# A two-layer decoder on one core: register queries of four units in one job, class rows over two DMA queues, the recurrence's last product on POOL, late loads as jobs

## The chip, the core and the metric

The kernel runs on one core of a Trainium2 chip. The metric is the device time of one execution in microseconds (us); three runs of the kernel before are shown. PE is TensorE, DVE VectorE, ACT ScalarE, POOL GpSimd, SP SyncE. Each engine takes its instructions in order, and an instruction that waits for a semaphore holds all that stand behind it on its engine.

## The reference

Two sequences of 256 tokens with 128 features go through six blocks, each with a layernorm ahead and a residual. A: self-attention, 16 heads of 8. X: cross-attention to a context of 512 tokens, 8 heads of 64. F: self-attention in which every token has one of two classes. D: a gated delta-rule recurrence over the tokens. Y: cross-attention, 16 heads of 64. E: a ternary-weight feed-forward with Gelu and layernorm. The parts that the change touches:

```python
# F: classes from a similarity to a fixed query, scaled over both sequences
sim = (qg_n[None, None] * q_n).sum(-1).mean(-1)
sim = (sim - sim.min()) / (sim.max() - sim.min())
pos = sim > 0.9
reg_out = (x_pos[:, :REG] + x_neg[:, :REG]) * 0.5      # REG = 5 first tokens, both classes
tok_out = jnp.where(pos[:, :, None, None], x_pos[:, REG:], x_neg[:, REG:])
# D: per token
state = state * (1.0 - bb * kk) + bb * (vt[..., :, None] * kt[..., None, :])
out_t = jnp.einsum('bhij,bhj->bhi', state, qt)
# E
h = layernorm(gelu(x @ absmean(W_fc).T)); y = h @ absmean(W_proj).T
```

## The kernel before

Attention is cut into 40 units: A 0 to 7, X 8 to 15, F 16 to 23, Y 24 to 39, one sequence's units after the other's (four per sequence in A, X and F, eight in Y). A and F units ("small") hold four heads and 256 keys, X and Y units ("wide") two heads and 512 keys. Of a unit PE makes the projections (`kq`, or `k` and `q`), the raw scores whose row maxima DVE takes (`max`), the transposition of these maxima (`turn`), the scores again with the maxima taken off (`sc`), the products with the values (`pv`), and the denominators (`den` for wide units, from sums that POOL makes; `zt` for small ones). ACT makes the exponentials, SP sends the row of maxima into the operand of the scores by DMA (`rows`, line 416 or 414) and places halves of keys and queries (lines 426, 433, 436). DVE's `norm` (lines 1064 to 1079) divides. `out` (line 732) multiplies all units of a sequence by the output weights, and DVE adds the residual (line 1179). Layernorm is `ln1` (DVE statistics, ACT root) and `ln2`, followed by `xT`, the transposition.

The order of the jobs is written out by hand for each engine in `ORDERS` (line 80), one list for SP, POOL, PE, ACT and DVE. Most PE jobs write one of three banks of PSUM, `AUX`, in turn (`BANK`); a job waits until the job three before it in PE's list has been consumed (`free`, `consumed`). Two banks, `ACC`, hold products and denominators of even and odd units, so unit a's products wait for the norm of a-2.

Classes. `cq` projects a query, DVE makes the dots and sums, `cr` the roots, `cs` transposes the similarity of one sequence to a row, which DVE copies (line 1207). `cl` (`classes`, line 1081) takes minimum and maximum over both rows, scales, compares and makes four mask rows; SP sends them with eight DMAs (`class_rows`, line 438), all on one semaphore; PE's first F scores wait for all eight (line 711). F's units of the first sequence follow.

Register queries. The first five tokens of F are attended by both classes. They are done a second time with the other class: per unit one `rs` (PE product of 20 query columns, DVE maximum and scaling at lines 1214 and 1215, ACT exponential at line 969), then per sequence `rt` (eight transpositions), `rv`, `rz`, and `rm` merges.

Recurrence. For one sequence `dp`, `dn`, `dt` prepare; then eight steps: PE's `dj` spreads key, value and query of one index to a bank, DVE multiplies (line 1263), ACT adds 1 to the decay (line 996), DVE runs the scan over the tokens (line 1269) and multiplies the state by the queries out of the bank (line 1272), POOL adds the term to the sum (line 566). `do`, `dv1`, `dv2`, `dy`, `dw` finish the block.

Loads. SP issues all 33 loads at the start (lines 448 to 473), before its jobs. POOL splits the weights of F, D and Y into halves after them (lines 518 to 533).

E. `tg` and `tw` make ternary weights, `tt` turns them, `eh` is product and Gelu of half a sequence (line 1012; ACT loads the function table again when Gelu and the logarithm or exponential alternate), `ev1` and `ev2` the layernorm, `et` the transposition, `eo` the output.

## Time and profile before

| | us |
|---|---|
| median of 3 runs | 433.93 |
| runs | 433.54, 433.93, 440.31 |
| profiled execution | 438.23 |
| its span, first to last instruction | 436.4 |
| busy, share of the span: PE | 344.8, 79% |
| DVE | 316.4, 73% |
| ACT | 234.7, 54% |
| POOL | 135.3, 31% |
| mean granted clock of PE | 0.873 of full speed |

The profile is of one execution. Busy shares are means over stages with different limits, so what a change is worth has to be read from the stage it touches: which wait ends last there. The granted clock has two levels, 1.2 and 2.4 GHz; 1.00 is the upper one and 0.50 the lower.

### The profile page before, as it was taken

The numbers are of one execution on the slowest core, as the hardware profiler recorded it, in microseconds if no ns is written. First come the engines' busy times: TensorE is split into PE (matmuls) and PEld (weight loads), VectorE is DVE, ScalarE is ACT, GpSimd is POOL, SyncE is SP. The second block draws the span as 40 slices with busy tenths as digits, with TensorE's granted clock in tenths as the row PEclk, the third lists the DMA queues.
The fourth block names the chain that finished last, engine by engine and source line by source line (L and its number), as shares of the span: only waits on it lengthen the run. The fifth ranks groups of instructions, "written<-read, shape, count | busy, mean of one in ns | idle before, by whom it ended". The sixth has DMA issues, their size and how long they took to land.

```text
span 436.4 us, 7164 instructions
## 1 busy us (share of the span) xinstructions
PE 344.8 (79%) x2396; PEld 180.5 (41%) x2396; DVE 316.4 (73%) x723; ACT 234.7 (54%) x488; POOL 135.3 (31%) x124
## 2 busy tenths in 40 slices
PE   2799888979989915999885565898999999977833
PEld 1334433534645501344442342344454654433612
DVE  5757787677776664579889898858988777569444
ACT  3435767657546710737772333456766566887241
POOL 3696000426328000000012212264544443526200
PEclk9857999999999975889986555799999999998875
DMA  7910022022110000000013001112122122200000
GB/s 200 268 20 2 1 50 50 12 55 58 37 38 2 0 1 3 2 2 3 0 45 103 0 0 25 38 41 63 44 52 58 45 48 57 53 20 0 2 12 12
DMA packets 23923, 16.62 MB, mean 38 GB/s; under 512 B 4896, under 2 KB 22736, under 8 KB 23888
## 3 DMA queue, kind: packets, MB, share of 16 engines
q1 hardware_dynamic: 23888, 16.17, 15.0%
q8 instruction: 20, 0.33, 0.3%
q14 instruction: 15, 0.12, 0.1%
HBM read 6.36 MB, written 0.26 MB: 15 GB/s over the span
## 4 chain that ended last, share of the span: by engine, by line
PE 47%; DVE 30%; ACT 7%; issue 6%; DMA 4%; SPq 4%; POOL 1%; ACTq 0%; DVEq 0%; POOLq 0%
PE ACC L627 7%; DVE maxima L1170 4%; PE AUX L716 4%; PE AUX L706 4%; PE AUX L575 4%; PE SC L603 3%; PE AUX L577 3%; PE AUX L576 3%; PE SC L604 3%; PE ACC L619 3%; DVE maxima L1172 3%; PE AUX L744 3%; DMA Q<-Ql 3%; PE AUX L723 2%; PE SC L597 2%
## 5 line engine op out<-in xcount | busy, mean ns | idle before, releaser
L873 ACT ACTIVATE Pr<-SC 128x512 f32<-128x512 f32 x160 | 89.8, 591 | 28.5 <-PE SC L604 16.0
L1170 DVE TENSOR_REDUCE maxima<-AUX 128x1 f32<-128x512 f32 x96 | 62.8, 685 | 16.6 <-PE AUX L706 16.4
L545 POOL TENSOR_TENSOR Psum<-Pr 128x512 f32<-128x512 f32 x24 | 31.6, 1315 | 111.6 <-ACT Pr L873 111.3
L627 PE MATMUL ACC<-Pr,V 128*64 128x256 f32 x384 | 58.2, 409 | 4.9 <-DVE zn L1079 2.7
L1172 DVE TENSOR_REDUCE maxima<-AUX 128x2 f32<-128x512 f32 x64 | 41.6, 682 | 15.0 <-PE AUX L716 14.5
L603 PE MATMUL SC<-Q,K 128*128 128x256 f16 x192 | 46.4, 274 | 1.4 <-DMA Q<-mrow 1.3
L604 PE MATMUL SC<-Q,K 65*128 65x256 f16 x192 | 46.4, 273 | 0.0
L706 PE MATMUL AUX<-K,Q 128*128 128x512 f16 x96 | 36.4, 401 | 8.0 <-DMA Q<-Ql 5.3
L716 PE MATMUL AUX<-Kr,Qr 97*128 97x256 f16 (+1 forms) x128 | 28.5, 328 | 13.7 <-DMA Qr<-R 10.5
L547 POOL TENSOR_TENSOR Psum<-Psum,Pr 128x512 f32<-128x512 f32 x24 | 31.1, 1296 | 22.8 <-ACT Pr L873 22.0
L627 PEld LDWEIGHTS ACC<-Pr,V 128*64 128x64 f32 x384 | 22.7, 139 | 28.5 <-issue 16.8
L938 ACT ACTIVATE mrow<-AUX 2x256 f16<-2x256 f32 (+1 forms) x40 | 14.7, 367 | 32.7 <-PE AUX L723 32.5
L548 POOL TENSOR_TENSOR Psum<-Psum,Pr 128x512 f32<-128x512 f32 x24 | 31.1, 1297 | 1.9
L922 ACT ACTIVATE K<-AUX 128x1024 f16<-128x1024 f32 x24 | 24.6, 1025 | 9.0 <-PE AUX L577 8.7
L560 POOL TENSOR_TENSOR R<-R,lng 128x256 f32<-128x256 f32 x1 | 0.7, 725 | 82.0 <-issue 82.0
L603 PEld LDWEIGHTS SC<-Q,K 128*128 128x128 f16 x192 | 18.8, 98 | 14.1 <-issue 10.6
L597 PE MATMUL SC<-Qr,Kr 97*128 97x512 f16 (+1 forms) x64 | 24.2, 419 | 0.0
L716 PEld LDWEIGHTS AUX<-Kr,Qr 97*128 97x128 f16 (+1 forms) x128 | 11.6, 110 | 29.8 <-issue 15.8
L1163 DVE TENSOR_TENSOR Kl<-AUX,K 128x512 f16<-128x512 f32 x24 | 16.4, 685 | 8.9 <-ACT K L922 8.9
L619 PE MATMUL ACC<-Pr,V 128*32 128x256 f32 x256 | 21.1, 406 | 0.9 <-ACT Pr L873 0.9
L927 ACT ACTIVATE V<-AUX 128x512 f32<-128x512 f32 x24 | 14.0, 592 | 13.0 <-PE AUX L577 12.8
L604 PEld LDWEIGHTS SC<-Q,K 65*128 65x128 f16 x192 | 18.8, 98 | 5.1
(339 smaller groups left out, 715.9 us busy)
## 6 DMA issues: line engine op xcount, KB each, us to landing
K<-K SPq DMA_DIRECT2D x48, 64.0 KB, 2.0
K<-Kl SPq DMA_DIRECT2D x48, 64.0 KB, 2.0
Q<-Q SPq DMA_DIRECT2D x24, 64.0 KB, 2.1
Q<-Ql SPq DMA_DIRECT2D x48, 32.0 KB, 1.9
csth<-in_const_dram SPq DMA_DIRECT2D x1, 532.0 KB, 5.8
zn<-in_c_Wq_dram SPq DMA_DIRECT2D x1, 512.0 KB, 8.3
wo_Y<-in_c_Wo_dram SPq DMA_DIRECT2D x1, 512.0 KB, 9.0
R<-in_ctx_dram SPq DMA_DIRECT2D x1, 384.0 KB, 4.2
```

The lines of the kernel that those rows point to most:

```text
L545: alone(nc.gpsimd.tensor_tensor(t, e[:, 0, :], e[:, 1, :], ALU.add), "sums_done")
L547: alone(nc.gpsimd.tensor_tensor(t, t, e[:, 0, :], ALU.add), "sums_done")
L597: last = mm(dst, Kr[0:n, b, u, k * P:(k + 1) * P], Qr[0:n, b, u % 3, 2 * half:2 * half + 2, :].rearrange("p j s -> p (j s)"), start=True, ...
L603: mm(dst[:, h * S:(h + 1) * S], K1[:, r, h, keys], Q12[:, r, h, :], start=True, stop=False)
L604: last = mm(dst[:, h * S:(h + 1) * S], K2[0:65, r, h, keys], Q12[0:65, r, 2 + h, :], start=False, stop=True)
L619: last = mm(ACC[32 * j:32 * j + 32, a % 2, 0:S], V8[:, 2 * b + k, 4 * u + j, :], Pr[:, c % 3, j * S:(j + 1) * S], start=(k == 0), stop=(k ...
L627: last = mm(ACC[64 * h:64 * h + 64, a % 2, 0:S], V[:, b * 4 + 2 * k + half, (2 * u + h) * 64:(2 * u + h + 1) * 64], Pr[:, c % 3, (2 * half ...
L706: last = mm(dst, Q12[:, r, e, rows], K1[:, r, e, :], start=True, stop=True)
L716: last = mm(dst[:, m * S:(m + 1) * S], Qr[0:n, b, u % 3, 2 * e + m, rows], Kr[0:n, b, u, :], start=True, stop=True)
L873: A(Pr[:, c % 3, half * 512:(half + 1) * 512], SC3[:, m % 3, :], ACT.Exp, scale=SCALE[p]).then_inc(sem("exp_done"), 1)
L1170: last = v.tensor_reduce(maxima[:, i % 2, t, m:m + 1], src, AX, ALU.max)
L1172: last = v.tensor_reduce(maxima[:, i % 2, t, 2 * m:2 * m + 2], src.rearrange("p (a s) -> p a s", a=2), AX, ALU.max)
```

## The change

- Register queries: the four `rs` jobs of a sequence become one; four products go to the four groups of 32 rows of one bank, and one maximum, one scaling and one exponential work on 128 rows. `rt` is two transpositions. The job waits for the sequence's last unit's projection. The query blocks have 8 columns in place of 5.
- Classes: each similarity row is copied and its minimum and maximum are taken from its bank at once; `cl` makes a threshold from them and compares unscaled values. The constants of the first five tokens are set earlier. SP sends the key rows and ACT the query rows, by sequence, with a semaphore for each sequence and kind.
- Recurrence: ACT copies the bank's queries to SBUF (`Qs`), POOL multiplies state and queries and adds. DVE keeps the first product and the scan; a scan waits for POOL's product of two steps before.
- Loads: those after the first eleven become five jobs (`ld`) in SP's order, after turns 1, 1, 2, 3 and 6.
- `out` for X and Y: the loop over units is the outer one, and only its last two units wait for their norms.
- `eh`: ACT does both Gelus of a sequence in the second job.
- All five orders are rewritten. Among the moves: unit 18's projection ahead of `out/1/1`; four value jobs `v/Y1` and `v8/2/1` between the last `cs` and the first F maxima; `k/24` behind `dn/0`; `rm`, `zt/23`, `out/2/1` and `ln1/3/1` between steps of the first recurrence; `tt/0`, `tw/1` five or more units earlier; `et/0`, `tt/1` behind `out/4/1`, and `eo/0` behind `eh/1/1`.

```diff
-NCH = R_QX + 16 * REG
+NQX = 8
+NCH = R_QX + 16 * NQX
...
     ("sp", """
+        turn/0/0 turn/1/0 ld/0/0 ld/0/1 turn/2/0 ld/0/2 turn/3/0 ld/0/3 k/8/0 turn/4/0 turn/5/0 k/9/0 turn/6/0 ld/0/4 q/8/0 turn/7/0
...
     ("pool", """
+        sc/15/01 sc/15/11 dn/0/0 ds/0/0 ds/0/1 ds/0/2 ds/0/3 ds/0/4 ds/0/5 ds/0/6 ds/0/7 dn/1/0 ds/1/0 ds/1/1 ds/1/2 ds/1/3 sc/24/01
+        sc/24/11 ds/1/4 ds/1/5 sc/25/01 sc/25/11 ds/1/6 ds/1/7 sc/26/01 sc/26/11 sc/27/01 sc/27/11 sc/28/01 sc/28/11 sc/29/01 sc/29/11
...
     ("pe", """
+        sc/15/00 pv/14/11 sc/15/01 sc/15/10 pv/15/00 sc/15/11 pv/15/01 den/14/0 pv/15/10 cs/0/0 v/Y0/2 pv/15/11 v/Y0/3 den/15/0 kq/18/0
+        out/1/1 v/Y0/4 v/Y0/5 v/Y0/6 xT/2/1 v8/2/0 v/Y0/7 cq/0/1 v/Y1/0 v/Y1/1 cs/0/1 v/Y1/2 v/Y1/3 v8/2/1 v/Y1/4 v/Y1/5 max/16/0
...
+        sc/39/01 pv/38/10 sc/39/10 sc/39/11 pv/38/11 pv/39/00 pv/39/01 den/38/0 pv/39/10 pv/39/11 den/39/0 out/4/1 tt/1/0 et/0/0 et/0/1
+        xT/5/1 eh/1/0 eh/1/1 eo/0/0 et/1/0 et/1/1 eo/1/0
...
     ("dve", """
+        dn/0/0 k/24/0 k/25/0 rz/1/0 dt/0/0 dj/0/0 dj/0/1 ds/0/0 dj/0/2 zt/22/0 ds/0/1 ds/0/2 dj/0/3 dj/0/4 res/2/1 ds/0/3 dj/0/5 zt/23/0
+        rm/1/0 k/26/0 ds/0/4 dj/0/6 ds/0/5 ds/0/6 dj/0/7 out/2/1 ln1/3/1 ds/0/7 ln2/3/1 xT/3/1 dv1/0/0 dv2/0/0 dp/1/0 dp/1/2 dn/1/0
+        dw/0/0 ln1/4/0 dt/1/0 ln2/4/0 dj/1/0 dj/1/1 ds/1/0 xT/4/0 dj/1/2 ds/1/1 ds/1/2 q/24/0 dj/1/3 dj/1/4 q/25/0 q/26/0 max/24/0
...
-            def class_rows():
-
-                sp.wait_ge(sem("cls_done"), 1)
-                for c, row in ((0, POSROW), (1, NEGROW)):
-                    for b in range(B):
+            def class_keys():
+
+                sp.wait_ge(sem("cls_done"), 2)
+                for b in range(B):
+                    for c, row in ((0, POSROW), (1, NEGROW)):
                         sp.dma_start(Kr[row:row + 1, b, :, :], cls_k[:, c, b, :].unsqueeze(1).to_broadcast([1, 4, S]))\
-                            .then_inc(sem("class_rows"), 16)
-                        sp.dma_start(Qr[row:row + 1, b, :, :, :].rearrange("p u j s -> p (u j) s"),
-                                     cls_q[:, c, b, :].unsqueeze(1).to_broadcast([1, 12, S])).then_inc(sem("class_rows"), 16)
+                            .then_inc(sem(f"class_rows_k{b}"), 16)
...
-                elif kind == "ds" and j >= 1:
-
+                elif kind == "ds":
+
+                    pool.wait_ge(sem("d_state"), 8 * i + j + 1)
                     consumed(pool, "dj", i, j)
-                    before = room(i, 2) if j == 1 else room(i, 7)
-                    alone(nc.gpsimd.tensor_tensor(room(i, 7), before, room(i, 2 + j % 2), ALU.add), "d_sum")
+                    alone(nc.gpsimd.tensor_tensor(room(i, 2 if j else 7), room(i, j % 2), Qs[:, j % 2, :], ALU.mult), "d_term")
+                    if j:
+                        alone(nc.gpsimd.tensor_tensor(room(i, 7), room(i, 7), room(i, 2), ALU.add), "d_sum")
...
-                        pe.wait_ge(sem("norm_done"), AT[p, j, n - 1] + 1)
-                        for t in range(2):
-                            for u in range(n):
+                        for u in range(n):
+                            if u >= n - 2:
+                                pe.wait_ge(sem("norm_done"), AT[p, j, u] + 1)
+                            for t in range(2):
...
+                    for u in range(4):
+                        last = mm(dst[32 * u:32 * u + 32, 0:S], Qx[0:ROWS, i, u, :, :].rearrange("p j r -> p (j r)"),
+                                  Kr[0:ROWS, i, u, :], start=True, stop=True, tile_position=(0, 32 * u))
...
+                elif kind == "cl":
+                    act.wait_ge(sem("cls_done"), 3)
+                    for b in range(B):
+                        for c, row in ((0, POSROW), (1, NEGROW)):
+                            act.dma_start(Qr[row:row + 1, b, :, :, :].rearrange("p u j s -> p (u j) s"),
+                                          cls_q[:, c, b, :].unsqueeze(1).to_broadcast([1, 12, S])).then_inc(sem(f"class_rows_q{b}"), 16)
...
                     A(kk, kk, ACT.Identity, bias=1.0).then_inc(sem("d_decay"), 1)
+                    if 8 * i + j >= 2:
+                        act.wait_ge(sem("d_term"), 8 * i + j - 1)
+                    free(A(Qs[:, j % 2, :], src[:, S:2 * S], ACT.Identity), job)
...
+                elif kind == "eh" and j == 1:
+                    for t in range(2):
+                        one = ("eh", i, t)
+                        act.wait_ge(sem("aux_ready"), BANK[one] + 1)
+                        free(A(hidden(i, t), bank(one), ACT.Gelu), one)
+                    nc.scalar.preload_act_table_set(LN_EXP)
...
+                then(v.tensor_tensor(ext[:, 4:5], ext[:, 0:1], ext[:, 2:3], ALU.min))
+                then(v.tensor_tensor(ext[:, 5:6], ext[:, 1:2], ext[:, 3:4], ALU.max))
+                then(v.tensor_scalar(ext[:, 6:7], ext[:, 5:6], ext[:, 4:5], 0.9, ALU.subtract, ALU.mult))
+                pos = cls_q[:, 0, :, REG:S]
+                then(v.tensor_scalar(pos, simrow[:, :, REG:S], ext[:, 4:5], ext[:, 6:7], ALU.subtract, ALU.is_gt))
+                v.tensor_scalar(cls_k[:, 0, :, REG:S], pos, BIG, -BIG, ALU.mult, ALU.add).then_inc(sem("cls_done"), 1)
+                v.tensor_scalar(cls_k[:, 1, :, REG:S], pos, -BIG, None, ALU.mult).then_inc(sem("cls_done"), 1)
+                v.tensor_scalar(cls_q[:, 1, :, REG:S], pos, -1.0, 1.0, ALU.mult, ALU.add).then_inc(sem("cls_done"), 1)
...
                 elif kind == "ds":
                     dve.wait_ge(sem("d_decay"), 8 * i + j + 1)
+                    if j >= 2:
+                        dve.wait_ge(sem("d_term"), 8 * i + j - 1)
                     at = room(i, 12, 2) if j % 2 == 0 else room(i, 8, 2)
-                    state = room(i, j % 2)
-                    then(v.tensor_tensor_scan(state, at[:, 0:S], at[:, S:2 * S], 0.0, ALU.mult, ALU.add))
-                    if j >= 2:
-                        dve.wait_ge(sem("d_sum"), 7 * i + max(1, j - 2))
-                    free(v.tensor_tensor(room(i, 2 + j % 2), state, bank(("dj", i, j))[:, S:2 * S], ALU.mult), ("dj", i, j))
+                    v.tensor_tensor_scan(room(i, j % 2), at[:, 0:S], at[:, S:2 * S], 0.0, ALU.mult, ALU.add).then_inc(sem("d_state"), 1)
```

## Rows read from the trace of the kernel before

**Rows 1.** Table by stretches: length, busy PE, PEld, DVE, ACT, POOL, granted clock, DMA.

```profile
160.00:170.00 10.00, 1.48 (x7) 0.84 (x8) 2.20 (x11) 0.00 (x0) 0.00 (x0) 0.50 0.02 4
170.00:176.00 6.00, 5.71 (x23) 1.93 (x22) 5.76 (x12) 1.44 (x3) 0.00 (x0) 0.50 0.00 0
240.00:250.00 10.00, 4.82 (x26) 3.41 (x27) 8.37 (x30) 2.59 (x10) 2.43 (x3) 0.50 0.00 0
280.00:390.00 110.00, 102.07 (x706) 54.15 (x703) 81.72 (x164) 72.35 (x137) 53.62 (x43) 1.00 0.20 48
380.00:400.00 20.00, 16.21 (x107) 8.00 (x104) 14.65 (x28) 16.89 (x29) 6.60 (x5) 0.91 0.09 21
```

**Rows 2.** Waits of PE: who for whom, total us, times, longest.

```profile
PE AUX L716 <- DMA Qr<-R: 10.5, 1, 10.5
```

**Rows 3.** Timeline of DVE, 152 to 161: start, us, then idle before it.

```profile
152.77 0.48 DVE L1145 SCALAR_TENSOR_TENSOR qn<-hi,cst,AUX 97x256 f16<-97x256 f16 x1 [0.88 <-ACT hi L914]
...
157.38 0.41 DVE L1207 COPY R<-AUX 1x256 f32<-1x256 f32 x1 [0.56 <-PE AUX L755]
...
157.89 1.25 DVE L1084 TENSOR_REDUCE ext<-R 1x1 f32<-1x502 f32 x2
...
160.11 0.41 DVE L1090 TENSOR_SCALAR R<-R 1x512 f16<-1x512 f32 x1
```

**Rows 4.** Chain that ended last, 161 to 169: start, us, what.

```profile
161.56 0.61 SPq L443
...
166.46 1.92 DMA Qr<-R
```

**Rows 5.** Groups by line and shape: count, busy, mean ns, idle before.

```profile
L566 POOL TENSOR_TENSOR R<-R 128x256 f32<-128x256 f32 x7 | 5.6, 797 | 14.4 <-DVE R L1272 14.2
...
L969 ACT ACTIVATE Preg<-AUX,mreg 20x256 f32<-20x256 f32 x8 | 3.7, 460 | 3.9 <-DVE mreg L1215 3.9
...
L1272 DVE TENSOR_TENSOR R<-R,AUX 128x256 f32<-128x256 f32 x8 | 3.4, 420 | 0.3
...
L1214 DVE TENSOR_REDUCE mreg<-AUX 20x1 f32<-20x256 f32 x8 | 3.3, 407 | 3.0 <-PE AUX L761 2.9
...
L1215 DVE TENSOR_SCALAR mreg<-mreg 20x1 f32<-20x1 f32 x8 | 1.1, 142 | 0.3
```

**Rows 6.** Timeline of DVE in the first recurrence.

```profile
230.69 0.68 DVE L1269 TENSOR_TENSOR_SCAN R<-R 128x256 f32<-128x256 f32 x1
...
235.65 0.90 DVE L1269 TENSOR_TENSOR_SCAN R<-R 128x256 f32<-128x256 f32 x1
...
246.02 0.60 DVE L1127 TENSOR_SCALAR xn<-x,mv,rstd 128x128 f32<-128x128 f32 x2
```

**Rows 7.** Timeline of POOL, first and last sums of the first recurrence.

```profile
232.96 0.72 POOL L566 TENSOR_TENSOR R<-R 128x256 f32<-128x256 f32 x1 [8.83 <-DVE R L1272]
...
242.32 1.78 POOL L566 TENSOR_TENSOR R<-R 128x256 f32<-128x256 f32 x2 [1.52 <-DVE R L1272]
```

**Rows 8.** Timeline of DVE in a wide unit's norm, beside POOL.

```profile
105.48 1.11 DVE L1079 SCALAR_TENSOR_TENSOR zn<-Zs,zn 128x256 f32<-128x256 f32 x1
```

**Rows 9.** Timeline of ACT, 378 to 394.6: first and last of seven table loads.

```profile
378.38 1.28 ACT L1012 ACT_TABLE_LOAD   x1
...
393.19 1.28 ACT L1014 ACT_TABLE_LOAD   x1
```

**Rows 10.** Timeline of PE at the end of Y.

```profile
404.23 1.98 PE L627 MATMUL ACC<-Pr,V 128*64 128x256 f32 x8 [1.96 <-DVE zn L1079]
...
409.01 0.60 PE L638 MATMUL ACC<-Psum,ones 128*64 128x256 f32 x4
...
412.01 3.81 PE L744 MATMUL AUX<-wo_Y,zn 128*128 128x128 f32 x32 [0.88 <-DVE zn L1079]
```

**Rows 11.** Timeline of SP, 25 to 45.

```profile
25.55 19.37 SPq L416 DMA_DIRECT2D Qr<-mrow  x4
```

**Rows 12.** DMA issues by line: KB each, us from issue to landing.

```profile
wo_Y<-in_c_Wo_dram SPq DMA_DIRECT2D x1, 512.0 KB, 9.0
```

More of the change, by code:

```diff
@@ L49, in constants @@
         half[0:96, R_BLK + j * S:R_BLK + (j + 1) * S] = ((p[0:96] % 32) // 8 == j)[:, None]
-    half[NEGROW, R_QX:R_QX + 16 * REG] = 1.0
+    half[NEGROW, R_QX:R_QX + 16 * NQX] = 1.0
     return c, half
@@ new lines @@
+        sc/31/01 sc/31/10 max/32/1 max/32/2 sc/31/11 max/32/3 pv/31/00 pv/31/01 pv/31/10 turn/32/0 tt/0/0 k/34/0 q/34/0 den/30/0
+        pv/31/11 den/31/0 max/33/0 sc/32/00 max/33/1 max/33/2 sc/32/01 sc/32/10 sc/32/11 max/33/3 q/35/0 out/4/0 turn/33/0 k/35/0
+        max/34/0 max/34/1 pv/32/00 pv/32/01 pv/32/10 pv/32/11 max/34/2 sc/33/00 sc/33/01 max/34/3 sc/33/10 sc/33/11 pv/33/00 pv/33/01
+        turn/34/0 q/36/0 k/36/0 pv/33/10 den/32/0 pv/33/11 max/35/0 max/35/1 sc/34/00 sc/34/01 max/35/2 sc/34/10 max/35/3 sc/34/11
@@ L312, in decoder @@
         R0 = sb("R0", [P, 17 * S])
+        Qs = sb("Qs", [P, 2, S])
         def room(b, i, n=1):
@@ L466, in _, with later @@
-            load(wdo[:], g["d_Wo"], "wo_in")
-            for p, n in (("X", "c0_bo"), ("F", "m_bo"), ("Y", "c1_bo")):
-                load(bias_out[p][:], bcast(g[n]), "vec_in")
-            load(qg[:], bcast(g["m_g"][0, 0, :]), "vec_in")
-            load(lng[:], bcast(g["d_lng"]), "vec_in")
-            load(lnb[:], bcast(g["d_lnb"]), "vec_in")
-            for b in range(B):
-                load(Qx[:, b].rearrange("p u j r -> p (u j r)"), ch[:, R_QX:R_QX + 16 * REG], "qx_in")
+            def later(group):
+                if group == 0:
+                    load(raw["m_Wqkv"], g["m_Wqkv"], "wm_in")
+                elif group == 1:
+                    for n in ("d_Wk", "d_Wq", "d_Wv", "d_Wg", "d_Wbeta"):
+                        load(raw[n], g[n], "wd_in")
+                elif group == 2:
+                    for n in ("c1_Wv", "c1_Wk", "c1_Wq"):
+                        load(raw[n], g[n], "wy_in")
+                elif group == 3:
+                    load(wo8["A"][:], g["a_Wo"], "wo_in")
+                    load(wo8["F"][:], g["m_Wo"], "wo_in")
+                    load(wo2["X"][:], g["c0_Wo"].rearrange("(u p) n -> p u n", p=P), "wo_in")
+                    load(wo2["Y"][:], g["c1_Wo"].rearrange("(u p) n -> p u n", p=P), "wo_in")
+                    load(wdo[:], g["d_Wo"], "wo_in")
+                else:
+                    for p, n in (("X", "c0_bo"), ("F", "m_bo"), ("Y", "c1_bo")):
+                        load(bias_out[p][:], bcast(g[n]), "vec_in")
+                    load(qg[:], bcast(g["m_g"][0, 0, :]), "vec_in")
+                    load(lng[:], bcast(g["d_lng"]), "vec_in")
+                    load(lnb[:], bcast(g["d_lnb"]), "vec_in")
+                    for b in range(B):
+                        load(Qx[:, b].rearrange("p u j r -> p (u j r)"), ch[:, R_QX:R_QX + 16 * NQX], "qx_in")
@@ L484, in _ @@
                     place_queries(i)
+                elif kind == "ld":
+                    later(j)
                 elif kind == "cl":
-                    class_rows()
+                    class_keys()
                 elif job == ("tg1", 0, 0):
@@ L1009, in _ @@
                     free(A(pjT if i else fcT, src, ACT.Identity), job)
-                elif kind == "eh":
-                    act.wait_ge(sem("aux_ready"), n + 1)
-                    free(A(hidden(i, j), src, ACT.Gelu), job)
-                    if j == 1:
-                        nc.scalar.preload_act_table_set(LN_EXP)
+                elif kind == "eh" and j == 1:
[4 more added lines that the diff above has]
+                    nc.scalar.preload_act_table_set(LN_EXP)
                 elif kind == "ev1":
```

296 lines of the change are left out of this document (131 added, 165 removed).

## The prediction

> **What bounds the kernel now.** The shares of the page come first (table above): PE 79%, DVE 73%, ACT 54%, POOL 31%, so no engine bounds the whole. The second view is the table by stretches, in which the reader looks for those where PE is not full. From 280 to 390 us PE is busy 102 of 110 us at full clock, and a new order gains little. From 160 to 170 PE works 1.48 us and all others are nearly idle. From 170 to 176 PE is full at half clock, with DVE just as full. From 240 to 250 DVE is busy 8.37 us, PE half. From 380 to 400 PE and ACT miss 3 to 4 of 20 us each [rows 1]. Third come the waits: PE's longest single one is 10.5 us, for a DMA [rows 2]. The rest is read from the timelines of these stretches.
>
> The profiled execution took 438.23 us, 1.8 of it around the span of 436.4. The sum is made against 438.2; the median of the runs shown, 433.93, is 4.3 us (1%) below, and I carry the change over to it in us.
>
> **Part 1, classes and their rows.** The last similarity row is copied at 157.38, minimum and maximum over both rows take 1.25, then two tiny operations and a scaling fill the time until the comparison at 160.11, three masks follow [rows 3], and the first DMA is issued at 161.56 [rows 4]. The new text reduces each row from its own bank: after the last transposition a copy (0.41) and two reductions of 251 columns (half of 1.25 for both) 1.0, three tiny operations 0.6, comparison 0.45, two key masks 0.45: 2.5 against 4.2. Gain 1.7.
>
> SP issues eight DMAs, 0.70 us apart from 161.56 on; the last is issued at 166.46 and lands 1.92 later; PE starts at 168.5 [rows 4], 7 us after the masks. Now each sequence has semaphores of its own, and PE waits for two issues on SP and two on ACT's queue. The trace shows no DMA issued by ACT. I price it as SP's with the same landing; bounds half and three times that. The second query issue comes 0.2 (third mask) plus 0.75 after the masks and lands 1.92 later: 2.9. Gain 4.0. The other sequence's rows are not wanted for four units.
>
> Unit 18's projection stands between the last transposition of x and the similarity: 0.88 of waiting for ACT and 1.6 of DVE work from 152.77 [rows 3]. It moves ahead of out/1/1, where 1.6 of DVE stand between the last norm and the residual add, though now covered partly by PE's accumulations, begun before that norm. Of 2.5 I keep 1.3. Part 1: 7.0; bounds 4 (ACT's issue is slow) and 12 (rival B).
>
> **Part 2, register queries.** Eight jobs become two. The reduction (0.41), the scaling (0.14) and the exponential (0.46) work on 256 columns before and after; so six times 0.55 leave DVE, six times 0.46 leave ACT [rows 5]: 3.3 and 2.8 us. Wider copies cost DVE 0.3. F is bound by PE and DVE in turn (5.71 and 5.76 of its first 6 us, [rows 1]), so I count half, 1.5; bounds 0 and 3.5.
>
> **Part 3, the recurrence.** DVE's step is decay product, scan, and query product 0.42, the last 16 times, 6.7 us in all [rows 5]. Eight steps run from the scan at 230.69 [rows 6] to the last sum at 244.1 [rows 7]: 13.4 us, 1.7 each. The query product goes to POOL, which so makes two operations a step in series, 0.72 when alone [rows 7] and 0.80 in the mean [rows 5], and ACT copies 256 columns from PSUM (at most the 0.46 of the exponential of as many; ACT is busy 2.6 of 10 us there, [rows 1]). The scan two steps on waits for POOL's term, and behind that scan in DVE's queue stand the other sequence's residual and normalisation and, in the second sequence, the projections of Y's first units.
>
> POOL and DVE disturb each other: a scan that met a POOL operation took 0.90 in place of 0.68 [rows 6], two POOL operations took 1.78 [rows 7], and a three-operand instruction of a wide norm took 1.11 [rows 8] where a product of its size takes 0.42. A step then costs between 1.6 (two POOL operations, no contact) and 2.4 (1.78 and half a scan, with handoffs). I take 2.0, near the measured pair. The first scan starts some 0.8 earlier, as a norm, a merge and a key subtraction of DVE now come behind it, so the last sum is at 229.9 + 0.7 + 8 x 2.0 = 246.6, 2.5 late. But the other sequence's normalisation, done at 246.6 [rows 6] and holding the statistics of the first until then, now lies beside POOL's steps: 2.0 back. On the way to Y's first queries three products and one scan fewer stand ahead in DVE's queue, 3 x 0.42 + 0.68, and stalls of 0.5 behind them: 2.5. Net gain 2; bounds 5 and a loss of 4.
>
> The Trainium skill, SBUF — State Buffer, section Who interferes with whom, says that a DVE instruction with two SBUF inputs and a POOL instruction that reads SBUF exclude each other for the whole instruction. The 1.11 us fit it; a scan lengthened by 0.22 is less than a whole POOL operation. By the rule a step holds 0.72, 0.72 and 0.68 in series, an estimate of 2.1 to 2.4 with handoffs, and the sum would be that of rival A.
>
> **Part 4, tail of Y.** The two Gelu jobs of sequence 0 stand apart with denominators between, and seven table loads of 1.28 us come of it, the first at 378.38, the last at 393.19 [rows 9]. Merged jobs need two. Five fewer are 6.4 us of an ACT that is busy 16.9 of 20 [rows 1]. Then statistics, the second ternary weights and the scaling stand in DVE's queue ahead of the norm of unit 37, for which PE waits 1.96 until 404.23 [rows 10]; those weights are now made five units earlier. The hidden transpositions, between the products of unit 38 and 39, go behind the last denominator. I take 5.5; bounds 3 and 8: PE itself is next.
>
> **Part 5, output begun early.** The last denominator ends at 409.6, the norm 2.3 later; 3.81 us of accumulation start at 412.01 [rows 10] and end at 415.8, 6.2 after the denominator. Now six units of eight (2.9) run beside the norm, and the last two (0.95) after it: 3.8. Gain 2.4. The other sequence's output, which filled that gap, moves under a later one; ACT's copies for it queue ahead of the last transposition: 0.4 lost.
>
> **Part 6, late loads and start.** SP reaches the first row at 25.55 [rows 11], after all load issues, so they held no row up: gain 0 to 1. POOL's splits move beside later projections of DVE, and rows 8 show what that costs: 1 to 2. Three value jobs fewer precede the first scores, 1 won. Zero; bounds 3 either way.
>
> **Sum:** 7.0 + 1.5 + 2 + 5.5 + 2.4 - 0.4 = 18, so 438.2 becomes 420, and the median 433.9 becomes 416.
>
> **Rivals.** A: POOL paces the recurrence. At 2.4 a step it loses 4 where I have a gain of 2: 422. For it, two operations in series that meet DVE's scans; against, the overlap seen in rows 6. Chance 0.18.
> B: the clock stays up over the class gap. It is at half level from 160 to 176 [rows 1]. With four value jobs moved into the gap and a wait 7 us shorter, F's first ten us would run at full clock; as DVE is full there too, about half of them come back: 411. Chance 0.13.
> C: the late loads bind the first stage. A small DMA lands in 1.92 [rows 4], the bulk load of wo_Y took 9.0 [rows 12]. Rows of three turns behind the loads may each land 7 late, half of it buffered, and the output weights, issued after turn/3, come when out/0/0 is due: 10 lost, 426, within 2%. Chance 0.13.
> D: slower. The clock falls in Y, units 24 to 39. PE is busy 102 us there [rows 1], and a matmul at half level takes twice as long; it decides from 18 / 102, so from 18% of the stretch at half level; at 28% the time is 444. For it: from 380 to 400 the clock is 0.91, after waits of 2 us; against: 1.00 over 110 us before. Chance 0.06.
> The forecast holds 0.50.
>
> **Numbers.** 416. With A, B, C and the bounds of parts 1, 3 and 4 the range is 404 to 428. 2%, 8.7 us, is about what a measurement of this kernel can tell from no change. Below 425.3: 0.50 x 0.97, 0.18 x 0.75 of A, all of B and 0.02 of C: 0.77. Within: 0.17. Slower: 0.06.
>
> **What would show it.** Right: PE's wait for class rows below 5 us; two table loads in Y's tail; the last output done under 4 us after the last denominator; query products on POOL at 2.0 a step. Wrong: DVE waiting for POOL's terms with over 2.3 a step; PE waiting for output weights near 55 us, or scores for row DMAs in the first 55; clock below 1 inside Y; a new wait of over 2 us in F or Y.

## The result, and the profile after the change

The changed kernel takes 419.85 us, median of four runs (416.23 to 419.95); the kernel before took 437.12, median of four, beside it. The ratio is 0.966 with a 95% interval of 0.957 to 0.975; it sets the changed kernel's runs against 433.54 and 433.93, as the other two runs of the kernel before, 440.31 and 442.62, were in a slower state of the chip. On the 433.93 us from which the forecast was made, the ratio gives 419.2, a gain of 14.7. Forecast were 416.0 us in a range of 404 to 428. The profiled execution of the changed kernel took 416.23 us, span 414.3; that of before 438.23, span 436.4.

The gain of the two profiled executions can be laid out by events that both traces have. Each line's gain is the time by which the changed kernel is ahead at that event, less the time by which it was ahead at the event above it. The copy of a unit's row is ScalarE's copy of its row of maxima, ahead of the DMA that sends it.

| stretch, ended by | before, us | after, us | won in it | forecast |
|---|---|---|---|---|
| start and A, DVE's first output added | 57.16 | 53.20 | 4.0 | 0 |
| X, its last output added | 146.68 | 142.81 | -0.1 | 0 |
| class gap, first class maxima on PE | 168.52 | 159.82 | 4.8 | 7.0 |
| F, copy of unit 23's row | 214.41 | 203.19 | 2.5 | 1.5 |
| recurrence, copy of unit 24's row | 276.10 | 262.28 | 2.6 | 2 |
| Y, last cross output added | 415.86 | 394.54 | 7.5 | 7.5 |
| end, last residual added | 433.40 | 411.66 | 0.4 | 0 |
| sum | | | 21.7 | 18 |

In this pair of executions Part 6 missed 4 us of gain and Part 1 counted 2 too many. The rest is within 1 us of its term, in size; whether for the reasons given is what the experiments ask.

The pair flatters the change. Its execution of the kernel before is 4.3 us longer than 433.93, its execution of the changed kernel 3.5 shorter than the shortest of the other three, so it shows 22 us where the ratio gives 14.7. The traces of the experiments tell where, as most of them leave a given stretch untouched. Over Y the changed kernel's 132.3 us are the shortest of eight kernels with the same order there; the others have 133.2 to 135.4. The kernel before has 139.8, and a variant of it with the same order in Y (before_ld) 137.4. So Y won between 2.0 and 7.5. Over the stretch that ends with X's last output, nine kernels with the changed kernel's order have 89.0 to 93.2, the kernel before 89.5 and its variant 91.6, so X won at most 2.7 and lost up to 3.7. The start won 3.2 to 4.5, F 0.9 to 3.6 and the recurrence 1.0 to 3.6.

The table by stretches, changed kernel, columns as in [rows 1]:

```profile
150.00:160.00 10.00, 5.16 (x22) 2.46 (x23) 3.99 (x16) 2.87 (x6) 0.00 (x0) 0.75 0.01 2
160.00:170.00 10.00, 9.90 (x44) 4.32 (x42) 7.55 (x12) 3.33 (x7) 0.00 (x0) 0.57 0.01 3
240.00:250.00 10.00, 5.37 (x30) 3.91 (x28) 9.29 (x28) 3.95 (x13) 1.40 (x2) 0.67 0.00 0
280.00:380.00 100.00, 93.89 (x669) 54.37 (x666) 85.96 (x164) 67.10 (x132) 54.99 (x44) 0.98 0.21 46
380.00:390.00 10.00, 4.56 (x22) 2.97 (x24) 5.99 (x8) 0.80 (x2) 3.33 (x3) 0.68 0.00 1
```

The reader should see three things. The class gap is now spread over 150 to 160, PE 5.16 us busy, and from 160 to 170, where F begins, the granted clock is 0.57, so rival B did not come. Y is as full as before and its clock 0.98 up to 380: no rival D there. And from 380 to 390 there is a hole, PE busy 4.56 at a clock of 0.68 and all other engines below 6; in the kernel before PE was busy 7.65 or more in each ten us from 380 to 410.

The waits of PE, changed kernel, columns as in [rows 2]:

```profile
PE ACC L637 <- DVE zn L1097: 6.9, 4, 5.9
...
PE AUX L767 <- DVE sim L1213: 4.4, 2, 2.6
...
PE AUX L727 <- DMA Qr<-R: 3.7, 1, 3.7
```

The wait for class rows was 10.5 us [rows 2] and is 3.7. Two waits are new: one of 5.9 us for a norm of Y, where the kernel before waited 2.0, and one of 2.6 us for the similarities of the first sequence. For those of the second both kernels wait, 1.8 us now for 3.9. The wait in Y, and the clock of 0.68 beside it, are two of the prediction's signs of being wrong.

The timeline of the changed kernel (start, us, engine, line, what, count, and in brackets the idle time ahead of it and its releaser), at the start, in the class gap, in the recurrence and in the tail of Y; it answers to [rows 3, 4], [rows 6, 7] and [rows 9 to 11]:

```profile
20.91 0.75 SPq L417 DMA_DIRECT2D Qr<-mrow  x1
23.75 0.64 PE L607 MATMUL SC<-Qr,Kr 97*128 97x512 f16 x1
...
151.59 0.41 DVE L1222 COPY R<-AUX 1x256 f32<-1x256 f32 x1 [0.56 <-PE AUX L767]
...
154.46 2.45 SPq L444 DMA_DIRECT2D Kr<-R  x4
...
156.03 0.38 ACT L939 ACTIVATE V<-AUX 128x256 f32<-128x256 f32 x1
156.19 1.56 ACTq L945 DMA_DIRECT2D Qr<-R  x1
...
157.79 2.21 ACTq L945 DMA_DIRECT2D Qr<-R  x3
...
159.82 0.59 PE L727 MATMUL AUX<-Kr,Qr 99*128 99x256 f16 x2 [3.67 <-DMA Qr<-R]
...
219.98 0.68 DVE L1290 TENSOR_TENSOR_SCAN R<-R 128x256 f32<-128x256 f32 x1
220.74 0.73 POOL L574 TENSOR_TENSOR R<-R,Qs 128x256 f32<-128x256 f32 x1 [7.76 <-DVE R L1290]
...
235.11 0.72 POOL L576 TENSOR_TENSOR R<-R 128x256 f32<-128x256 f32 x1
...
364.17 1.28 ACT L1031 ACT_TABLE_LOAD   x1
...
366.93 1.28 ACT L1032 ACT_TABLE_LOAD   x1
...
380.23 1.59 POOL L555 TENSOR_TENSOR Psum<-Psum,Pr 128x512 f32<-128x512 f32 x1
380.62 1.75 DVE L1332 SCALAR_TENSOR_TENSOR R<-R,mv,w_X 128x512 f32<-128x512 f32 x1
...
382.41 1.63 DVE L1333 SCALAR_TENSOR_TENSOR R<-R,rstd,wr_A 128x512 f32<-128x512 f32 x1
...
385.44 1.98 PE L637 MATMUL ACC<-Pr,V 128*64 128x256 f32 x8 [5.86 <-DVE zn L1097]
...
394.54 0.42 DVE L1189 TENSOR_TENSOR x<-x,AUX 128x256 f32<-128x256 f32 x1 [1.56 <-PE AUX L756]
```

What it shows, in this order. The first row's DMA is issued at 20.91 for 25.55 [rows 11]. From the copy of the second similarity row to SP's first class row it takes 2.87 us, for 4.18 [rows 3, 4]: 1.3 of the 1.7 forecast. From there to the first maxima it takes 5.36, for 6.96 [rows 4]: 1.6 of the 4.0 forecast. ScalarE comes to its query rows only at 156.19, behind value copies, and the first of its issues takes 1.56 us, the next three follow 0.74 apart. In the recurrence eight steps run from 219.98 to 235.83, 15.85 us, 1.98 a step, forecast 2.0. In Y's tail two table loads are left of seven [rows 9]. The hidden layer's scaling, four DVE operations, takes 1.63 to 1.84 us each beside GpSimd's sums, and stands ahead of the norm for which PE waits 5.86; in the kernel before it stood there too, but two of its four operations took 0.75.

### The profile page after: what moved, and what is told of

Read it like the earlier page. It is cut to its first block, busy times and chain, and to the rows that moved or that the text cites. A ratio compares the mean times of both kernels' runs of the same rounds, so it can differ in the third digit from the quotient of the medians.

```text
span 414.3 us, 7150 instructions
## 1 busy us (share of the span) xinstructions
PE 332.4 (80%) x2384; PEld 182.8 (44%) x2384; DVE 311.7 (75%) x697; ACT 232.6 (56%) x493; POOL 149.6 (36%) x140
## 4 chain that ended last, share of the span: by engine, by line
PE 45%; DVE 35%; ACT 7%; issue 6%; POOL 2%; DMA 2%; SPq 1%; ACTq 0%; DVEq 0%; POOLq 0%
PE ACC L637 7%; DVE maxima L1180 4%; DVE maxima L1182 3%; PE AUX L585 3%; PE AUX L727 3%; PE AUX L716 3%; PE SC L613 3%; PE AUX L756 3%; PE SC L614 3%; PE AUX L587 3%; PE AUX L586 3%; PE ACC L629 2%; PE SC L607 2%; DVE Qr L1161 2%; PE ACC L648 2%
## 5 line engine op out<-in xcount | busy, mean ns | idle before, releaser
L881 ACT ACTIVATE Pr<-SC 128x512 f32<-128x512 f32 x160 | 90.9, 594 | 34.9 <-PE SC L614 22.5
L1182 DVE TENSOR_REDUCE maxima<-AUX 128x2 f32<-128x512 f32 x64 | 40.7, 683 | 12.1 <-PE AUX L727 11.6
L716 PE MATMUL AUX<-K,Q 128*128 128x512 f16 x96 | 35.2, 397 | 8.3 <-DMA Q<-Ql 4.2
L637 PEld LDWEIGHTS ACC<-Pr,V 128*64 128x64 f32 x384 | 24.1, 140 | 29.9 <-issue 20.2
L727 PE MATMUL AUX<-Kr,Qr 97*128 97x256 f16 (+1 forms) x128 | 26.6, 314 | 9.1 <-DMA Qr<-R 3.7
```

The source lines that it names most:

```text
L637: last = mm(ACC[64 * h:64 * h + 64, a % 2, 0:S], V[:, b * 4 + 2 * k + half, (2 * u + h) * 64:(2 * u + h + 1) * 64], Pr[:, c % 3, (2 * half ...
L716: last = mm(dst, Q12[:, r, e, rows], K1[:, r, e, :], start=True, stop=True)
L727: last = mm(dst[:, m * S:(m + 1) * S], Qr[0:n, b, u % 3, 2 * e + m, rows], Kr[0:n, b, u, :], start=True, stop=True)
L881: A(Pr[:, c % 3, half * 512:(half + 1) * 512], SC3[:, m % 3, :], ACT.Exp, scale=SCALE[p]).then_inc(sem("exp_done"), 1)
L1182: last = v.tensor_reduce(maxima[:, i % 2, t, 2 * m:2 * m + 2], src.rearrange("p (a s) -> p a s", a=2), AX, ALU.max)
```

## The experiments

A warning on how they are read. Eight of the kernels here have the same instructions up to the class stage, and yet the second similarity row was copied at 150.6 to 155.8 us in their profiled executions: the granted clock fell to half for a few us in different places. So I compare stretches between two near events, with the same stretch of the other kernels beside it where their orders are the same, and totals only with their intervals. Each ratio is to the kernel before, and the changed kernel's is 0.966 (0.957 to 0.975); where the intervals overlap, the totals do not tell a variant from the changed kernel.

**Class rows, copies first or rows first (rows_early).** ScalarE's class job moves ahead of three copies:

```
-  v/Y1/4 v8/2/1 v/Y1/5 cl/0/0      (ScalarE's order)
+  cl/0/0 v/Y1/4 v8/2/1 v/Y1/5
```

> The four query rows of the classes are issued by ScalarE ahead of its last three copies of value and V8 products (the changed kernel: behind them). Theory (the second queue lost its gain because ScalarE's copies stand ahead of the issues and the first issue took 1.56 us): DVE's last mask at 154.5 us is followed at once by the issues, and the first maxima of the class stage start 8.2 us after the first copy of the class row now, 6.5 to 7.0 us then; the end comes 1.2 to 1.7 us earlier (ratio to the kernel before 0.962 to 0.963 where the changed kernel had 0.966). Rival (the rows' landing or the issue itself is the price, or the three copies then late hold TensorE's banks): 8.0 to 9.5 us, end 0 to 1 us later.

Measured: 419.93 us, ratio 0.968 (0.955 to 0.981). From copy to first maxima 7.62 us, for 8.23. The timeline:

```profile
158.62 1.84 SPq L444 DMA_DIRECT2D Kr<-R  x3
158.82 1.33 ACTq L945 DMA_DIRECT2D Qr<-R  x1
...
162.94 0.38 ACT L939 ACTIVATE V<-AUX 128x256 f32<-128x256 f32 x1
...
163.37 0.93 PE L727 MATMUL AUX<-Kr,Qr 99*128 99x256 f16 x4 [4.70 <-ACT V L939]
```

The rows go out 0.2 us after SP's, and now PE is released by the V8 copy behind them, which frees its bank. So it is the sharing of one engine that costs, whichever stands first. The 7.62 us lie between the theory's 6.5 to 7.0 and the rival's 8.0 to 9.5: neither held. A cleaner reading stands in the kernel of the hidden layer's scaling below. Its class jobs are those of the changed kernel, but its last value copies were being done when the masks came:

```profile
157.72 0.38 ACT L938 ACTIVATE V<-AUX 128x256 f32<-128x256 f32 x1
157.78 2.45 SPq L443 DMA_DIRECT2D Kr<-R  x4
...
157.98 1.32 ACTq L944 DMA_DIRECT2D Qr<-R  x1
...
161.38 2.64 PE L726 MATMUL AUX<-Kr,Qr 99*128 99x256 f16 x10 [3.54 <-DMA Qr<-R]
```

There 3.60 us pass between SP's first row and the maxima, not 5.36; the kernel with the loads first has 3.60 too, and the one with the Gelus apart 6.30, as ScalarE comes to its rows 2.9 us after SP there. So 3.60 is the two queues at their best, still 0.7 over the forecast's 2.9; 0.6 of it is the first issue, 1.32 us for the 0.75 that the forecast gave it.

**Class rows on one queue, by sequence (rows_sp).**

```
 for b in range(B):
     ... two key rows of b on SP ...
+    sp.wait_ge(sem("cls_done"), 3)
+    ... two query rows of b on SP ...
-(ScalarE's job "cl")
```

> All eight class rows go out on SyncE, by sequence (two key rows and two query rows of sequence 0, then those of sequence 1); ScalarE issues none. Theory (order by sequence is what the gain was, the second queue gave nothing): four issues at 0.61 us after the masks and 1.5 to 1.9 us of landing, first class maxima 6.9 to 7.5 us after the first copy of the class row (changed kernel 8.2), end 0.7 to 1.3 us earlier. Rival (the second queue carries the gain, four issues in a row are the price): 8.2 to 9.6 us, end 0 to 1.4 us later.

Measured: 419.31 us, ratio 0.968 (0.960 to 0.977). The timeline:

```profile
155.82 0.41 DVE L1220 COPY R<-AUX 1x256 f32<-1x256 f32 x1 [0.56 <-PE AUX L771]
...
158.69 1.23 SPq L444 DMA_DIRECT2D Kr<-R  x2
...
159.97 0.74 SPq L448 DMA_DIRECT2D Qr<-R  x1
...
162.78 1.40 PE L731 MATMUL AUX<-Kr,Qr 99*128 99x256 f16 x6 [2.39 <-DMA Qr<-R]
```

From copy to maxima 6.96 us, the theory's lower end, and 4.09 of it from SP's first row. The kernel before needs 6.96 from SP's first row, so the order by sequence gives 2.9. The second queue adds 0.5 to that where ScalarE is free (3.60), and takes 1.3 away where copies stand ahead as in the changed kernel (5.36). The total does not show a gain of 1 us. The Trainium skill, DMA: Bandwidth & Descriptors, section Issuing engines are not separate DMA queues, says that starting DMAs on several engines at once saves only the time of issuing. The trace agrees: two issues of 0.74 and 0.71 us on SP are what the second queue can take off, and 0.5 us is what it took where ScalarE was free.

**Similarities later (cs_late).** PE's `cs/0/0` goes behind `den/15/0`, DVE's behind norms 14 and 15.

```
-  cs/0/0 v/Y0/2 pv/15/11 v/Y0/3 den/15/0 kq/18/0      (PE)
+  v/Y0/2 pv/15/11 v/Y0/3 den/15/0 cs/0/0 kq/18/0
```

> The turn of sequence 0's similarities into a row stands behind the last denominators of X in TensorE's order, and the copy and extrema of it behind the last two norms in DVE's. Theory (the 2.56 us wait at 134.6 us, and the half clock after it, is what X's end lost): the last denominators of X come at 136.0 us for 138.4 in the changed kernel, and the end 2 to 2.4 us earlier. Rival (DVE is the bound there, and its work for the row then falls into the gap behind the last norm): denominators 1 to 2.4 us earlier, but the first class maxima and the end within 0.5 us of the changed kernel.

Measured: 419.96 us, ratio 0.970 (0.963 to 0.977): the end is not earlier, as the rival had it. PE's wait of 2.6 us is gone. From the similarity's sum to X's last output added it takes 7.56 us for the changed kernel's 8.56, but nine kernels with the changed kernel's order have 7.03 to 9.45 there, so a gain is not shown. The stretches, of this kernel twice, of the changed kernel, and of the one at 7.03 (prod_sb, below):

```profile
130.00:140.00 10.00, 8.07 (x55) 3.55 (x54) 9.62 (x25) 5.68 (x13) 4.17 (x3) 1.00 0.01 2
140.00:150.00 10.00, 7.83 (x45) 5.69 (x46) 4.72 (x18) 3.99 (x10) 0.00 (x0) 0.83 0.00 0
...
130.00:140.00 10.00, 7.26 (x40) 2.88 (x38) 6.57 (x18) 2.87 (x8) 4.00 (x3) 0.83 0.01 2
...
130.00:140.00 10.00, 6.78 (x47) 3.22 (x47) 8.04 (x21) 4.40 (x11) 4.21 (x3) 1.00 0.01 2
```

The last two kernels wait 2.6 us for the similarities alike. In one the granted clock is 0.83 from 130 to 140 and 1.00 from 140 to 150, in the other 1.00 in both, and with the clock up the early order is as quick as the late one. What the wait itself costs is not separated from the clock. DVE, busy 9.62 of 10, is the fullest engine in this kernel.

**The hidden layer's scaling later (ev2_late).**

```
-  ev2/0/0 den/37/0 den/38/0 den/39/0      (DVE)
+  den/37/0 den/38/0 den/39/0 ev2/0/0
```

> DVE's scaling of sequence 0's hidden layer (four operations of 1.6 to 1.8 us beside GpSimd's sums) stands behind the last norm of the cross attention and not ahead of norms 37 to 39. Theory (it alone makes TensorE's 5.86 us wait at 385.4 us): that wait falls to about 2 us, the four operations take 0.75 us each in the last projection's 3.8 us, the clock stays up in the last units, and the end comes 3.5 to 4.5 us earlier. Rival (the last norms are paced by ScalarE's inversions or GpSimd's sums, or the hidden layer's turn is then late): the wait stays over 4 us, or a new one of 2 to 4 us stands after the projection; end within 1 us.

Measured: 415.70 us, ratio 0.959 (0.950 to 0.967). From the copy of unit 32's row to the last residual added 85.2 us; the changed kernel has 88.9, and seven others with its order there 88.8 to 90.0. So 3.6 to 4.8 us, and the last kernel below, with the same edit, repeats it. The timeline:

```profile
391.35 0.75 DVE L1331 SCALAR_TENSOR_TENSOR R<-R,mv,w_X 128x512 f32<-128x512 f32 x1
...
393.59 0.75 DVE L1332 SCALAR_TENSOR_TENSOR R<-R,rstd,wr_A 128x512 f32<-128x512 f32 x1
394.26 0.41 DVE L1188 TENSOR_TENSOR x<-x,AUX 128x256 f32<-128x256 f32 x1
```

The operations take 0.75 each with GpSimd idle; PE's wait for the norm is gone, and the clock from 380 to 390 is 1.00 for 0.68. Theory held, but for one point: the operations start only 1 us ahead of the last projection's end at 392.37, and the residual add behind them comes at 394.26, 1.9 us after it.

**The recurrence's product back on DVE (prod_dve, prod_sb).** Sequence 0 only. In the first kernel DVE multiplies from PSUM, so the bank is held until then; in the second from ScalarE's copy.

```
 v.tensor_tensor_scan(...).then_inc(sem("d_state"), 1)
+if i == 0:
+    dve.wait_ge(sem("d_state"), j + 1)
+    v.tensor_tensor(room(i, 2 + j % 2), room(i, j % 2), <bank, or Qs[:, j % 2, :]>, ALU.mult)
```

> Sequence 0's query product of the recurrence goes back to DVE, from PSUM, right behind each scan; GpSimd keeps the sums alone, and ScalarE copies no query product of this sequence. Sequence 1 stays as in the changed kernel. Theory (GpSimd's product and sum, 2.0 us a step in turn, pace sequence 0 and cost it 2.5 us): first scan to last sum 13.4 to 14 us for 15.85, DVE's scans shorter (0.65 us for 0.85 to 1.10), the turn of the output 2 to 2.5 us earlier against the first scan, and the end too. Rival (DVE is as full as GpSimd there: eight products of 0.42 us return to it, so the norms and the mask work behind it slide): the last sum comes 0 to 1 us earlier and the end 0 to 1 us later.

Measured: 425.24 us, ratio 0.975 (0.966 to 0.984). First scan to last sum 20.70 us, 4.85 more and not 2 less; the changed kernel and nine others with its order there have 15.85 to 16.6. From the copy of unit 23's row to unit 24's 64.5 us for 59.1. Theory and rival both fell. The trace shows a new wait, DVE for the next decay products on PE, 3.1 us in three pieces, 1.1 at the longest:

```profile
233.01 0.69 DVE L1290 TENSOR_TENSOR R<-AUX,R 128x512 f32<-128x512 f32 x1 [1.13 <-PE AUX L817]
...
239.92 0.72 POOL L576 TENSOR_TENSOR R<-R 128x256 f32<-128x256 f32 x1 [3.23 <-DVE R L1302]
```

PE's products need a bank, and the bank is freed by DVE's query product, which now stands behind DVE's other work: PE waits 6.5 us in four pieces for it. Hence the second kernel.

> Sequence 0's query product on DVE again, but from ScalarE's copy of it, which frees the PSUM bank as in the changed kernel; GpSimd only sums. Theory (what the earlier run with the product on DVE lost, 4.8 us between first scan and last sum, came from banks held until DVE's product and not from the product's engine): first scan to last sum 15 to 17.5 us (changed kernel 15.9, product on DVE from PSUM 20.7), no wait of a scan's step on TensorE over 0.5 us, and the end within 2 us of the changed kernel. Rival (DVE itself is the bound there: eight products of 0.4 us and the semaphore after each scan are the price): 18.5 to 21 us, end 3 to 6 us later.

Measured: 418.47 us, ratio 0.961 (0.952 to 0.971). The first scan and the last sum:

```profile
219.36 0.68 DVE L1297 TENSOR_TENSOR_SCAN R<-R 128x256 f32<-128x256 f32 x1
...
236.37 0.72 POOL L576 TENSOR_TENSOR R<-R 128x256 f32<-128x256 f32 x1 [2.27 <-DVE R L1303]
```

From one to the end of the other 17.73 us, just over the theory's range and below the rival's; unit 23's row to unit 24's 61.2. So of the 4.85 us the bank made 3.0, and the product on DVE itself, with the wait that it adds behind each scan, 1.9. In these orders the product on GpSimd is a gain of 1.1 to 1.9 us at the last sum, not a cost. The totals of the changed kernel and of this one cannot be told apart.

**Loads first, and loads late in the kernel before (loads_first, before_ld).**

```
+for n in range(5): later(n)         (SP, ahead of its jobs; "ld" does nothing)
```

> All the late loads are issued at the start again, ahead of the first row's job; all orders stay. Theory (the first stage's gain of 4 to 5.5 us comes from the new orders of TensorE, ScalarE and GpSimd there, not from the loads): first scores within 0.7 us of the changed kernel's 23.75 us, first output projection within 1 us of 52.45. Rival (rows and loads shared SyncE and the DMA engines, and the late issue freed them): first scores 1.5 to 4.5 us later, first projection 2 to 4 us later, end 2 to 4 us later.

Measured: 423.89 us, ratio 0.972 (0.965 to 0.979), 4.0 us over the changed kernel's median. The rival held, beyond its size: first scores 4.5 us later, unit 4's row copied and A's first output added 6.4 later. The timeline:

```profile
16.62 2.20 SPq L405 DMA_DIRECT2D bias_X<-in_c_bo_dram  x1
...
22.20 0.75 SPq L417 DMA_DIRECT2D Qr<-mrow  x1
...
28.27 1.01 PE L607 MATMUL SC<-Qr,Kr 97*128 97x512 f16 x2 [4.31 <-DMA Qr<-mrow]
```

ScalarE has copied the row at 20.51, as in the changed kernel. SP comes to it 1.3 us later, since it still issues loads, and scores start 6.07 us after the issue and not 2.84: the row waits with the loads, the last of which land at 28.7. The other way round:

```
-turn/0/0 turn/1/0 turn/2/0 turn/3/0 ...                  (SP, kernel before)
+turn/0/0 turn/1/0 ld/0/4 ld/0/0 ld/0/1 turn/2/0 ld/0/2 turn/3/0 ld/0/3 ...
```

> The kernel before with one thing changed: its late loads are issued behind the second unit's row and spread over the next rows as in the changed kernel (the broadcast vectors ahead of the others, since an early job of this kernel reads them). Theory (the start's gain needs both, rows that come early by the new orders and loads that then stand behind them): first scores 0.8 to 1.6 us earlier than the kernel before's 29.60 us, and the end 0 to 2 us earlier. Rival (the loads alone hold the gain of 4 to 6 us): first scores 3 us or more earlier, end 3.5 to 6 us earlier.

Measured: 441.13 us, median of ten runs from 437.67 to 443.02. The seventeen runs of the kernel before beside them go from 433.28 to 443.07 with a median of 438.35. The ratio of 1.011 (1.006 to 1.016) takes only the shorter nine of those, so a loss is not shown, and there is no gain: outside both expectations. First scores at 29.61, as before, for the row is copied at 25.15 in both, in the kernel before 3.7 us after SP has issued its last load. A's first output is added at 58.25 for 57.16. So loads late alone win nothing. New orders alone (loads_first) bring the row to 20.51, but add the first output at 59.58; together they add it at 53.20. The gain belongs to neither alone.

**Two Gelu jobs apart (gelu_apart).**

```
-  eh/0/1 sc/37/00 turn/38/0            (ScalarE; the job did both tiles)
+  eh/0/0 sc/37/00 eh/0/1 turn/38/0     (each its own tile and a table load behind it)
```

> ScalarE takes the two hidden tiles of sequence 0 apart, one unit's exponentials between them, each followed by a table load as in the kernel before; two more switches, four loads where the changed kernel has two. Theory (the loads stood on the path to the last scores, 1.28 us each): last denominators 2.4 to 3 us later than the changed kernel's against the start of unit 37's scores, end 2.4 to 3 us later. Rival (TensorE waits there for GpSimd's sums and DVE's norms anyway, and the loads hide behind those): 0 to 0.8 us later.

Measured: 422.31 us, ratio 0.967 (0.959 to 0.975). Two loads more:

```profile
372.41 1.28 ACT L1032 ACT_TABLE_LOAD   x1
...
374.31 1.28 ACT L1031 ACT_TABLE_LOAD   x1
```

Unit 38's row is copied 1.9 us later against unit 37's, and the end comes 1.1 later against it (50.70 us for 49.59; 49.0 to 49.9 in seven others). Between theory and rival: of 2.6 us of loads 1.9 reach the next row and 0.8 of them are taken back, in a tail where PE waits for the hidden layer's scaling anyway.

**Output waiting for the last norm (out_wait).** In X and Y, both sequences.

```
-for u in range(n):
-    if u >= n - 2: pe.wait_ge(sem("norm_done"), AT[p, j, u] + 1)
+pe.wait_ge(sem("norm_done"), AT[p, j, n - 1] + 1)
+for u in range(n):
```

> The last projections wait for the last norm before their first matmul; the order of the matmuls stays. Theory (24 of 32 matmuls are done ahead of the last norm in the changed kernel): from the start of the last denominators to the end of the last projection 7.0 to 7.4 us for 4.8, end 2 to 2.6 us later. Rival (TensorE, having waited for nothing, runs its matmuls at the upper clock then, 0.11 us each, and the first 24 hid little): end 0 to 1 us later.

Measured: 429.77 us, ratio 0.985 (0.978 to 0.992). In the tail 5.63 us from the last norm's end to the output added, for 1.57: 4.1 lost, more than the theory's 2.6. And in the middle of Y, where neither looked, unit 32's row to unit 33's takes 16.98 us for 9.88. Ten others have 10.0 to 11.1 there, so 5.8 to 7.1 us are lost:

```profile
334.44 6.68 PE L755 MATMUL AUX<-wo_Y,zn 128*128 128x128 f32 x32 [4.13 <-DVE zn L1096]
...
334.40:341.20 6.80, 6.76 (x35) 6.73 (x36) 0.86 (x3) 0.00 (x0) 0.00 (x0) 0.55 0.00 0
```

The same 32 matmuls took 3.74 us in the changed kernel, at a clock of 1.00. Here the granted clock is 0.55: 28 of them start 0.21 us apart, only the last four 0.11. PE pays the wait, and then half clock after it. In the kernel before this output stood later in the order and did not wait for its norm; the early place needs the early start.

**Register queries in four jobs again (rs4).**

```
-rs/0/0                                  (PE, DVE, ScalarE, both sequences)
+rs/0/0 ... rs/0/1 ... rs/0/2 ... rs/0/3   (32 partitions each, a bank each)
```

> The changed kernel with its one job of register queries a sequence cut into four again: four banks, four maxima, four scalings and four exponentials a sequence, on 32 partitions each, side by side in the orders. The rest stays. Theory (the one job is worth what its sum said, 1.5 us, and the rest of that stage's gain is the new orders): from the copy of the first class unit's row (turn 16) to that of the last (turn 23) 40.4 to 41.2 us for 39.4 in the changed kernel and 42.2 in the kernel before; end 1 to 2 us later. Rival (the one job is worth the whole 2.8 us of the stage): 41.8 us or more, end 2.5 us later or more.

Measured: 426.17 us, ratio 0.975 (0.968 to 0.981). Unit 16's row to unit 23's 45.2 us for 39.4, past the rival's bound; 4.9 of the 5.8 between units 18 and 19. Part is waiting, part clock:

```profile
170.00:180.00 10.00, 7.70 (x50) 3.58 (x49) 7.72 (x20) 7.35 (x15) 0.00 (x0) 0.84 0.01 3
180.00:190.00 10.00, 9.26 (x121) 4.98 (x119) 6.74 (x15) 3.41 (x7) 0.00 (x0) 0.74 0.00 1
```

The changed kernel has 1.00 in both. I placed the four jobs, side by side in three banks, where the kernel before had spread them, so 5.8 is no price of the one job. What it does show is that a few small jobs, placed like this on a full PE, DVE and three banks, cost more than their own time.

**All three (best).** Edits of ev2_late, cs_late and rows_sp in one kernel.

> Three edits of the changed kernel together: hidden layer's scaling behind the last norm, similarities' turn behind X's last denominators, the eight class rows on SyncE by sequence. If their gains stand apart and add up (4 us, 1 us and 1 us by the stretches of the earlier runs), 5.5 to 6.5 us less than the changed kernel, ratio to the kernel before 0.950 to 0.955. If the class edits are hidden by each other or by the clock, the hidden layer's 4 us alone: 0.957 to 0.960.

Measured: 413.59 us, median of six (411.93 to 415.71), ratio 0.947 (0.941 to 0.953). This beats both kernels; its interval lies wholly under the changed kernel's. Copy to maxima is 6.97 us for 8.23 and unit 32's row to the end 85.1 for 88.9, so these two keep their gains beside each other, 5.0 us in sum. Similarity to X's last output is 7.49 for 8.56, inside the spread of the early order. What the two class edits add to ev2_late's 415.70 the totals do not show, as the two intervals overlap.

```profile
156.92 1.23 SPq L442 DMA_DIRECT2D Kr<-R  x2
...
161.02 3.24 PE L729 MATMUL AUX<-Kr,Qr 99*128 99x256 f16 x12 [2.41 <-DMA Qr<-R]
```

## Why the prediction came out as it did

That the total came out near is partly luck. In the profiled pair two errors of opposite sign met, +4 in Part 6 and -2 in Part 1, and 21.7 stands for 18. In the runs the gain is 14.7, for 18 again, and of the 7 us between pair and runs, Y and X explain the largest parts that the traces show. The chance of faster, by the prediction's own terms, adds up to 0.75, not 0.77.

- **Part 6, "so they held no row up: gain 0 to 1"**, is the step that failed. For the kernel before it is true: there the row is copied 3.7 us after SP has issued the last load. But the new orders copy it at 20.51 us for 25.15, and there the loads do hold it. At A's first output each change alone wins nothing and both together 4 us. Which of the moved jobs brings the row earlier, the three value jobs fewer among them, was not tested by itself, nor were the 1 to 2 us booked for POOL's splits.
- **Part 1, "Gain 4.0"** for the rows, is the mis-sized term: 1.6. "I price it as SP's" was wrong twice: ScalarE's first issue takes 1.32 to 1.56 us, and the queue is not only DMA's; value copies stand in it. The bound "ACT's issue is slow" was the case. The arithmetic won 1.3 of 1.7. What is left of the gap's 4.8 us, 1.9, I put down to the move of unit 18's projection and its neighbours, forecast 1.3; no run moved it alone, and in kernels with the same order it comes out between 0.5 and 1.9. The similarity put early in PE's queue brought a wait of 2.6 us that I did not see; what it costs is not shown (cs_late).
- **Part 2**: F won 2.5, forecast 1.5, inside the bounds of 0 and 3.5. rs4 speaks for a larger price of small jobs, but its own orders confound it; how the 2.5 divide between the one job and the new orders stays open.
- **Part 3**: the step of 2.0 (1.98) and the net of 2 (2.6) were right in size, and rival A did not come. The two halves of the net came too: counted from unit 23's row, the last sum is 2.95 later ("2.5 late") and what follows it up to unit 24's row 5.55 shorter (forecast 4.5). One reason was wrong. I booked the 2.5 against the product's move. But with the product back on DVE the steps take 17.73 us and not fewer, 20.70 if it also holds the bank. With the residual and the norms of the other sequence placed into the recurrence, DVE has no time to spare either: it waits 0.8 us in all from 219 to 237. That these placed jobs are what makes 15.85 us of 13.4 is likely, but no run took them out. ScalarE's copy, which I counted as an addition, is what frees the bank. The first scan came 0.5 us later against unit 23's row, and not 0.8 earlier.
- **Part 4**: two loads as forecast. Y with its tail won the 7.5 of Parts 4 and 5 in the profiled pair, but 2.0 to 7.5 over all traces with these orders, so that this term was hit exactly is luck. "PE itself is next" was wrong: the scaling, left ahead of norm 37, now meets GpSimd's sums with all four of its operations, where in the kernel before it was two. PE waits 5.86 us there for 1.96, and about 4 us more were to be had (ev2_late).
- **Part 5**: last output 3.8 us after the last denominator, as forecast. That the early start also carries the other sequence's output in the middle of Y (out_wait, 5.8 to 7.1) was not in the sum.
- **Rival C**: PE waits for no output weights near 55 us and for no row behind the late loads.

On the engines' contact the prediction set a row against a rule. The scaling shows it again: 0.75 us with GpSimd idle, 1.63 to 1.84 beside sums that themselves take 1.59 in place of 1.27. The Trainium skill, SBUF — State Buffer, section Who interferes with whom, says that of a DVE instruction with two SBUF inputs and a GpSimd one that reads SBUF one waits until the other is done. The trace agrees in kind: 0.75 and a sum of 1.27 in a row would be 2.02, and what is seen lies a little below. So does the recurrence's step, 1.98 us for the 2.1 to 2.4 that the prediction worked out by this rule.
